# Edge projections of a graph attention layer in four 64x64 tiles of the array, with the residual add in two halves

### Which function is being tuned?

```python
def gnn(h, W_fc, attn_l, attn_r, W_res, src, dst):     # h: 50000 x 768, 12 heads of 64; 25000 edges, sorted by dst
    hh = h.reshape(n, 12, 64)
    ft = einsum('nhd,ed->nhe', hh, W_fc)
    a1, a2 = einsum('nhd,hd->nh', ft, attn_l), einsum('nhd,hd->nh', ft, attn_r)
    e = leaky_relu(a1[src] + a2[dst], 0.2)
    alpha = softmax of e over the edges of each dst
    agg = segment_sum(alpha[:, :, None] * ft[src], dst)
    res = einsum('nhd,ed->nhe', hh, W_res)
    return relu((res + agg).reshape(n, 768))
x = layernorm(x + gnn(x, ...))                           # all in fp32
```

### What does the change do?

Both projections of a block are cut into 64x64 tiles. For each of the six chunks four matmuls take the place of one: rows of the array (features of one head, `i`) by columns (64 of the 128 edges, `j`); the zero blocks of the weights are no longer multiplied. The two halves `i` go to PSUM banks of their own. So the result lies by halves in PSUM, and `add_up` adds the residual in two instructions, each with an accumulated sum of its own, which the step for the negative mean then adds. The two waits of the projections also count a semaphore up (`hold`).

```diff
--- before.py
+++ after.py
@@ -17,6 +17,7 @@
 C = F // P
 PAIR = 2 * D + 2
 M2 = 96 + H // 2
+QUARTERS = ((0, 0), (1, 0), (0, 1), (1, 1))
 EPS = 1e-5
 SLOPE = 0.2
 BIG = 1 << 20
@@ -70,6 +71,9 @@
 
         all_cols = sb("all_cols", [P, NBLK, 5], i32)
 
+
+        def w_res_of(i):
+            return w_node[D * i:D * i + D, 0, D * i:D * i + D]
 
         held = sem("held")
         s_const, s_w, s_attn = sem("s_const"), sem("s_w"), sem("s_attn")
@@ -400,13 +404,13 @@
             aggT = buf("aggT", [P, 4, F])
             res2 = buf("res2", [P, R, F])
             junk2 = buf("junk2", [P, 2, F])
-            part2 = buf("part2", [P, R, 1])
+            part2 = buf("part2", [P, R, 2])
             negmean2 = buf("negmean2", [P, R, 1])
             ssq2 = buf("ssq2", [P, R, 1])
             var2 = buf("var2", [P, R, 1])
             rstd2 = buf("rstd2", [P, R, 1])
 
-            proj = psum[:, 0:F]
+            proj = psum[:, 0:1024].rearrange("p (i w) -> p i w", i=2)[:, :, 0:C * D].rearrange("p i (c e) -> p i c e", c=C)
             turned = psum[:, 2 * 512:2 * 512 + F]
             zT = psum[:, 4 * 512:4 * 512 + F]
             score_ps = psum[:, 6 * 512:6 * 512 + P]
@@ -600,16 +604,20 @@
                             last.then_inc(sums_turned, 1)
 
                     def project_node(b):
-                        wait(pe, res_set, b.n)
+                        hold(pe, res_set, b.n)
                         for c in range(C):
-                            nc.tensor.matmul(proj[:, c * P:(c + 1) * P], xdT[:, b.s, c * P:(c + 1) * P],
-                                             w_node[:, c, 0:P], start=(c % 4 == 0), stop=False)
+                            for i, j in QUARTERS:
+                                at, to = slice(D * i, D * i + D), slice(D * j, D * j + D)
+                                nc.tensor.matmul(proj[to, i, c, :], xdT[at, b.s, c * P + D * j:c * P + D * j + D],
+                                                 w_res_of(i), start=(c == 0), stop=False)
 
                     def project_sums(b):
-                        pe.wait_ge(aggT_set, b.n + 1)
+                        hold(pe, aggT_set, b.n + 1)
                         for c in range(C):
-                            last = nc.tensor.matmul(proj[:, c * P:(c + 1) * P], aggT[:, b.q, c * P:(c + 1) * P],
-                                                    w_agg[:], start=False, stop=(c in (3, C - 1)))
+                            for i, j in QUARTERS:
+                                at, to = slice(D * i, D * i + D), slice(D * j, D * j + D)
+                                last = nc.tensor.matmul(proj[to, i, c, :], aggT[at, b.q, c * P + D * j:c * P + D * j + D],
+                                                        w_agg[at, at], start=False, stop=(c == C - 1))
                         last.then_inc(proj_done, 1)
 
                     def score_pair(b):
@@ -725,9 +733,13 @@
                     def add_up(b):
                         dve.wait_ge(proj_done, b.n + 1)
                         wait(dve, out_done[b.s], b.uses - 16)
-                        nc.vector.scalar_tensor_tensor(out=res2[:, b.s, :], in0=proj, scalar=0.0, in1=xd[:, b.s, :],
-                                                       op0=ALU.max, op1=ALU.add, accum_out=part2[:, b.s, :]
-                                                       ).then_inc(res_set, 1)
+                        for i in range(2):
+                            last = nc.vector.scalar_tensor_tensor(
+                                out=res2[:, b.s, :].rearrange("p (c i e) -> p i c e", c=C, i=2)[:, i],
+                                in0=proj[:, i], scalar=0.0,
+                                in1=xd[:, b.s, :].rearrange("p (c i e) -> p i c e", c=C, i=2)[:, i],
+                                op0=ALU.max, op1=ALU.add, accum_out=part2[:, b.s, i:i + 1])
+                        last.then_inc(res_set, 1)
                         if b.level < len(LEVELS) - 1:
                             dve.wait_ge(aggT_set, b.n + 1)
                             to = (slice(2 * b.j, 2 * b.j + 2) if isinstance(b.j, int) else bass.ds(2 * b.j, 2))
@@ -736,7 +748,8 @@
                                 aggT[:, b.q, :].rearrange("p (c w) -> p c w", c=C)[:, :, 0:P:P - 1]
                                 ).then_inc(passed_set, 1)
                         dve.wait_ge(res_set, b.n + 1)
-                        nc.vector.tensor_scalar(negmean2[:, b.s, :], part2[:, b.s, :], -1.0 / F, None, ALU.mult
+                        nc.vector.tensor_scalar(negmean2[:, b.s, :], part2[:, b.s, 0:1], part2[:, b.s, 1:2],
+                                                -1.0 / F, ALU.add, ALU.mult
                                                 ).then_inc(mean_set, 1)
 
                     def weigh(b):
```

### Where does the old version spend its time?

One profiled execution on the slowest core, in us unless ns is written; L12 is line 12 of the kernel. 1 busy time (PEld: TensorE's weight loads), 2 busy tenths in 40 slices (PEclk: granted clock), 3 DMA queues, 4 the chain that ended last, 5 costly groups with the idle time before them and its releaser, 6 DMA issues.

```text
span 2086.0 us, 62919 instructions
## 1 busy us (share of the span) xinstructions
PE 1977.1 (95%) x19296; PEld 1898.1 (91%) x19296; DVE 1528.9 (73%) x5017; ACT 1205.4 (58%) x2087; POOL 1336.6 (64%) x1696
## 2 busy tenths in 40 slices
PE   6999999999999995999999999999999999999994
PEld 6999999999999995898999998999999998999984
DVE  5888888888888885667767767767766766776763
ACT  4888888888888884444444444444444444444441
POOL 2444444444444445688888878888888887888852
PEclk9999999999999997999999999999999999999997
DMA  6999999999999997555556666666666666666631
GB/s 238 365 398 396 396 394 398 398 394 396 398 394 397 397 396 258 154 151 164 171 171 185 185 175 190 195 186 196 199 189 196 204 190 193 205 199 193 207 118 43
DMA packets 172737, 535.82 MB, mean 257 GB/s; under 512 B 57851, under 2 KB 86173, under 8 KB 172692
## 3 DMA queue, kind: packets, MB, share of 16 engines
q1 hardware_dynamic: 118420, 325.42, 43.3%
q0 software_dynamic: 54272, 209.83, 31.4%
HBM read 326.57 MB, written 235.18 MB: 269 GB/s over the span
## 4 chain that ended last, share of the span: by engine, by line
issue 27%; POOL 26%; PE 4%; POOLq 2%; DVE 1%; ACT 1%; DMA 0%; ACTq 0%; DVEq 0%
POOL xs L530 9%; POOL out_dram L566 8%; POOL xd L530 3%; POOL rstd L559 3%; POOL edge_terms L530 2%; PE psum L605 1%; PE psum L580 1%; PE psum L611 1%; POOLq L57 1%; POOLq L530 1%; PE psum L590 0%; ACT xdT L688 0%; DMA xd<-in_x_dram,idx 0%; POOLq L58 0%; DVE res L728 0%
## 5 line engine op out<-in xcount | busy, mean ns | idle before, releaser
L237 PE MATMUL psum<-w_node,xT 128*128 128x130 f32 x4704 | 592.9, 276 | 2.2 <-DVE res L295 2.2
L237 PEld LDWEIGHTS psum<-w_node,xT 128*128 128x128 f32 x4704 | 559.1, 191 | 2.4 <-issue 2.4
L356 POOL TENSOR_SCALAR negmean<-part 128x1 f32<-128x1 f32 x392 | 202.7, 517 | 404.6 <-DVE res L295 403.4
L683 ACT COPY aggT<-psum 128x768 f32<-128x768 f32 x201 | 160.6, 799 | 511.9 <-PE psum L580 455.1
L265 ACT ACTIVATE junk<-res,negmean 128x768 f32<-128x768 f32 x392 | 368.2, 939 | 116.5 <-POOL negmean L356 116.5
L295 DVE SCALAR_TENSOR_TENSOR res<-psum,xin 128x384 f32<-128x384 f32 x784 | 401.4, 548 | 0.0
L605 PE MATMUL psum<-w_node,xdT 128*128 128x128 f32 x2412 | 313.8, 280 | 34.6 <-DVE res L728 34.4
L825 DVE TENSOR_SCALAR res<-res,negmean,rstd 128x768 f32<-128x768 f32 x201 | 127.9, 679 | 288.7 <-POOL rstd L559 288.7
L605 PEld LDWEIGHTS psum<-w_node,xdT 128*128 128x128 f32 x2412 | 286.8, 193 | 56.8 <-DVE res L728 56.8
L248 PE MATMUL psum<-ident,xin 128*128 128x128 f32 x2352 | 322.4, 274 | 11.1 <-DMA xin<-in_x_dram 11.1
L611 PE MATMUL psum<-w_agg,aggT 128*128 128x128 f32 x2412 | 312.5, 280 | 0.0
(11 more groups left out here) (84 smaller groups left out, 2275.8 us busy)
## 6 DMA issues: line engine op xcount, KB each, us to landing
xin<-in_x_dram SPq DMA_DIRECT2D x196, 768.0 KB, 7.4
out_dram<-res SPq DMA_DIRECT2D x195, 768.0 KB, 5.1
dst_row<-in_dst_rows_dram SPq DMA_DIRECT2D x100, 128.0 KB, 4.8
apart<-apart_rows SPq DMA_DIRECT2D x402, 3.0 KB
xd<-in_x_dram,idx POOLq DMA_INDIRECT x201
out_dram<-res,out_idx POOLq DMA_INDIRECT x201, 4.1
passed_terms<-wmd SPq DMA_DIRECT2D x200, 0.2 KB
edge_terms<-source_terms,idx POOLq DMA_INDIRECT x196
```

The lines of the kernel that those rows point to most:

```text
L237: last = nc.tensor.matmul(ps[:, c // 3, c % 3, :], xT[:, t % 2, c * P:(c + 1) * P], w_node[:, c, :], start=True, stop=True)
L356: nc.gpsimd.tensor_scalar(negmean[:, s, j, :], part[:, s, j, 0:1], part[:, s, j, 1:2], -1.0 / F, ALU.add, ALU.mult).then_inc(mean_ready, 1)
```

### What were the times without the change?

| | before |
|---|---|
| median of 3 runs | 2087.31 us (2086.57 to 2088.46) |
| the profiled execution | 2088.2 us, span 2086.0 us |
| granted TensorE clock, mean over the span | 0.984 of full speed |
| busy share of the span: TensorE, VectorE, ScalarE, GpSimd | 95%, 73%, 58%, 64% |
| TensorE and GpSimd busy, 900 to 1500 us | 580.75 and 481.97 of 600 us |
| `add_up` on VectorE (L728), 201 times | 954 ns each |
| read of its accumulated sum, 201 times | 82 ns each |

### What did the forecast say?

GpSimd, issuing without a break, was taken to bound the edge stage; TensorE's 1.4 us a pair would become waiting and VectorE's extra fit idle time, summing to about zero with a few microseconds off the ends: 2084 us, between 2050 and 2115.

### Faster or slower?

New time over old: 1.0623, so slower.

| | before | after |
|---|---|---|
| median | 2087.86 us (2086.57 to 2088.46, 4 runs) | 2220.37 us (2207.41 to 2222.58, 4 runs) |
| ratio after / before | | 1.0623, 95% interval 1.0581 to 1.0664 |
| span of the profiled execution | 2086.0 us | 2219.5 us |
| granted TensorE clock, mean over the span | 0.984 | 0.934 |
| instruction packets (16 KB each) fetched by DMA | 25 | 268 |

What follows compares the result with a forecast made beforehand.

Steps and rivals of the forecast that it cites:

- The step that failed: Edge stage, TensorE: four projections gain about 0.35 us each, 1.4 us a pair, which should become a longer wait of TensorE.
- the sum on GpSimd's chain: Edge stage: net effect on GpSimd's time about zero; a few microseconds may come off the stage's start and drained end.
- GpSimd sets the pace: Edge stage, 900 to 2000 us: GpSimd issues without a break, its transfers, gaps and rstd steps filling 1098 of 1100 us.
- its slack: Edge stage, TensorE: it waits 34.0 us for the residual add between 900 and 2000 us, 0.37 us a pair of blocks.
- The estimate of a projection: TensorE, edge stage: 48 instructions at 25 ns, 1.2 us a projection, against 1.55 us before the change.
- The add in two halves: VectorE's residual add: grows from 954 ns to 2 x 548 ns plus 82 ns, some 0.2 us a block, within idle time.
- such a stretch: GpSimd's transfers, already stretched (1237 and 1219 ns beside 1008 ns): a new rhythm may ease or worsen this; no size given.
- The way named for the other side: TensorE's projections: small tiles at 36 ns each, 1.72 us a projection, giving about 2120 us; chance of slower 0.25.

### Why was the prediction wrong?

**The cause.** The change makes the kernel 132 us slower (2087.86 to 2220.37 us) because TensorE's edge loop became too long to stay in the engine. A lap grew from 998 to 2150 instructions; in every lap 11 instruction packets were fetched by DMA again (189 from 1000 to 1950 us, where the old kernel fetched none), and after each of its 20 jumps back TensorE stood still for about 6 us, until 1.6 to 1.9 us after a packet had landed, and then ran at half the clock for a while. A lap of four pairs took 7.2 us longer; 20 times that are 144 us, so that the whole loss lies in this loop. With TensorE's loop written out, so that nothing jumps back, and all of the change kept, the kernel took 2097.97 us: 122 of the 132 us were gone, though 219 packets were still fetched. And the old kernel with nothing but longer laps (2978 instructions, 7 laps) became slower by 22 us, with stalls at its jumps back.

**The step that failed.** The prediction said that the 48 small matmuls of a projection in place of 12 cost TensorE only their execution, and that what TensorE gains turns into a longer wait for the residual add, so that the sum on GpSimd's chain is about zero. It priced the instructions by how fast they execute and not by where they come from. The fetch of a lap is a wait of a new kind, which no row of the trace before shows, as the lap of 998 instructions was not fetched again. What could have been read ahead of the run: the change more than doubles TensorE's lap, and the loop jumps back 20 times. Without the jump the step holds in its place: TensorE then waited 82.9 us for the residual add in 1100 us, 34.0 us before.

**GpSimd sets the pace: right before, no longer after.** The prediction took GpSimd as the engine that issues without a break and so sets the time. Before, its transfers, gaps and small steps fill 1098 of 1100 us, though 26 us of the gaps are short waits for VectorE, which the prediction passed over. After the change, in a stretch of the same 1100 us with 19 stalls of TensorE in it, GpSimd waits 69.0 us for the variance, 19 times, and 51.3 us for the residual add, 22 times. Its 12.0 us a pair were the limit only as long as no other engine lost more than its slack; TensorE had 0.37 us a pair before, and the small tiles gave it about 2.5 us a pair more (four projections of 0.93 in place of 1.55 us), but the stall takes some 6 us in one piece and half the clock follows it.

**The estimate of a projection: too slow.** It was put at 1.2 us, from 25 ns an instruction in the scoring step. The trace after shows 48 instructions in 0.79 us of weight loads, 16.5 ns each, for 1.42 us before. The Trainium skill, "TensorEngine Tiling (Array Packing)", section "Key Properties", says that different tiles can load weights and multiply at the same time; the trace agrees for 64x64 tiles: 9648 weight loads of 144 ns each fit into 174.5 us of busy time, about eight at once, and a projection's loads took 0.79 us. With both projections in 64x128 tiles a projection took 1.56 us as before. The term was mis-sized, but off the path.

**The add in two halves: not free.** The prediction put the 0.2 us a block that the second add costs into VectorE's idle time. With this add alone in the old kernel the time was 2103.03 us, 15 us more: GpSimd's gather of `xd` went from 1237 to 1289 ns, that of `xs` from 1023 to 1048 ns, on the engine that sets the pace. Over the four gathers of a pair and 98 pairs that makes the 15 us. The prediction had named such a stretch as a risk and given it no price. These 15 us are more than what separates the changed kernel with TensorE's loop written out from the old one (10 us), and the larger part of what separates the kernel with 64x128 tiles from it (25 us).

**The way named for the other side** had the right sign and the wrong mechanism: the prediction named matmuls at 36 ns each as what could make the kernel slower, at 2120 us. They were faster than that (48 in 0.93 us at the full clock), and the time was 100 us longer.

**What stays open.** Announcing the jump back by a hint gave 2177.01 us: the stall at the head of a lap fell to about 2.7 us, but a second one of 1.3 to 3.6 us inside the first group of matmuls stayed. Where exactly the limit lies was not found: with both projections in 64x128 tiles the lap has 1382 instructions and was not fetched again (33 packets in all, 2113.31 us), with one of them in 64x64 tiles it has 1766 and was (220 packets, 2231.14 us). Why that kernel, with shorter stalls, is as slow as the one with all the small tiles was argued from TensorE's longer work and not tested. The stall at a jump is 3 to 4 us with laps of 1766 and 2978 instructions and about 6 us with 2150: in the former one instruction packet lands in each stall, in the latter two in most, one after the other. Why the second is needed there stays open, and so does what stretches GpSimd's gathers.

### What carries over to other kernels?

Cutting matmuls into small tiles multiplies the instructions, so count the instructions of one lap of the engine's loop before and after, and look at the instruction queue's packets: if they come in every lap (11 here, none before), the loop is being fetched again at every jump back. "Issue" time at the head of a lap, ahead of a line that the change did not touch, is the sign of it; a shorter lap, or that engine's loop written out, takes it away. And where an engine without a break sets the pace, as GpSimd here, time given back on another engine can be worth nothing, while extra work on a third one can still stretch it: with TensorE's loop written out the cheaper projections brought no gain, and the add in two halves cost 15 us.

### What did the runs show of the hardware?

- A lap of 1382 instructions on TensorE was not fetched again, laps of 1766, 2150 and 2978 were. A lap of 2978 instructions brought 14 packets (1085.1 to 1233.4 us), one of 2150 brought 11, one of 1766 brought 9, and the laps of 998 and 1382 none from 1000 to 1950 us.
- A stall at a jump back ends 1.6 to 1.9 us after an instruction packet has landed, in all 20 stalls of the changed kernel and in the six of the old kernel with the long lap. A stall with one packet in it took 3.1 to 4.0 us in the latter.
- Nearly the same count of packets can cost much or little: 268 with jumps back came with a loss of 132.5 us, 219 in straight code left 36.1 us of short issue waits on one line, none of them over 2.5 us.
- After 6.1 us of idle time the granted clock of TensorE was 0.50, and it was still 0.50 some 8 us after the work resumed; a group of 11 matmuls took 2.69 us where 12 take 1.60 us.
- 64x64 tiles made a projection 1.8 times as fast in weight loads (0.79 for 1.42 us); with 64x128 tiles a projection took 1.56 us in place of 1.55.
- With VectorE's add in two halves, GpSimd's gathers of rows took longer (`xd` 1289 for 1237 ns, `xs` 1048 for 1023 ns), while GpSimd waited for that add only 0.9 us in 1100 us; its gathers of the source terms and its scatters did not (1008 and 1218 ns, 1008 and 1219 before).
